# The 72 expert tiles written out on every engine, and tile rows loaded four ahead

**Trace summary.** The page is one execution under the profiler, slowest core; times in us unless marked ns, Lnnn a source line. Parts: engine busy times, 40 slices in busy tenths (PEclk is TensorE's granted clock), DMA queues, the critical chain, the costliest instruction groups (busy, mean ns, idle before and its releaser), DMA issues.

```text
span 948.2 us, 18285 instructions
## 1 busy us (share of the span) xinstructions
PE 750.4 (79%) x5366; PEld 460.2 (49%) x5367; DVE 585.9 (62%) x2086; ACT 444.6 (47%) x1091; POOL 364.9 (38%) x461
## 2 busy tenths in 40 slices
PE   3679999999999999861599999636767677787783
PEld 1234454545454545331599999613434223455462
DVE  6677787878787887446333333235564488878721
ACT  2016665656575666740466666413554301343431
POOL 6003333626363544654000000167775301245474
PEclk8559999999999999995799999856887888889897
DMA  3651434343444332013122222213324411111120
GB/s 98 126 119 50 92 73 89 99 84 104 81 103 84 90 88 62 19 43 95 54 64 66 65 62 66 72 56 95 105 68 133 170 56 45 52 60 54 43 67 28
DMA packets 77532, 73.05 MB, mean 77 GB/s; under 512 B 15556, under 2 KB 65480, under 8 KB 77288
## 3 DMA queue, kind: packets, MB, share of 16 engines
q1 hardware_dynamic: 65294, 55.73, 22.8%
q0 software_dynamic: 6656, 14.69, 5.1%
q10 hardware_dynamic: 5514, 1.79, 1.3%
HBM read 47.40 MB, written 24.77 MB: 76 GB/s over the span
## 4 chain that ended last, share of the span: by engine, by line
PE 51%; DVE 26%; POOL 8%; issue 6%; ACT 4%; DMA 4%; SPq 1%; ACTq 0%; POOLq 0%; DVEq 0%
PE bank L709 8%; PE bank L875 7%; PE bank L884 7%; PE bank L658 7%; DVE M L1703 4%; PE bank L682 4%; DVE arena L2068 4%; POOL arena L1531 4%; PE bank L1035 3%; PE bank L659 2%; DVE M L1704 2%; DVE M L1701 1%; DMA arena<-k_dram 1%; PE bank L718 1%; DVE M L1707 1%
## 5 line engine op out<-in xcount | busy, mean ns | idle before, releaser
L1186 ACT ACTIVATE arena<-bank 128x512 f32<-128x512 f32 x320 | 188.1, 599 | 126.0 <-PE bank L682 123.6
L658 PE MATMUL bank<-arena 96*128 96x384 bf16 (+3 forms) x512 | 145.0, 323 | 41.2 <-DMA arena<-k_dram 16.4
L1480 POOL TENSOR_SCALAR_AFFINE_SELECT arena<-arena 128x512 f32<-128x512 f32 (+1 forms) x160 | 83.5, 543 | 192.5 <-ACT arena L1186 192.1
L1531 POOL DMA_INDIRECT arena<-ys_dram,yrow x64 | 61.5, 961 | 177.0 <-DMA ys_dram<-arena 159.4
L1701 DVE TENSOR_REDUCE M<-bank 128x1 f32<-128x512 f32 x128 | 87.5, 688 | 61.6 <-PE bank L659 60.2
L682 PE MATMUL bank<-arena 128*128 128x384 bf16 (+3 forms) x512 | 122.3, 301 | 3.8 <-ACT arena L1186 3.4
L658 PEld LDWEIGHTS bank<-arena 96*128 96x128 bf16 x512 | 52.0, 101 | 129.2 <-issue 43.4
L1244 ACT ACTIVATE arena<-bank,arena 128x128 f32<-128x128 f32 x288 | 82.1, 367 | 48.5 <-PE bank L875 48.4
L659 PE MATMUL bank<-mask_a,identb 128*128 128x128 bf16 x512 | 102.8, 232 | 0.0
L709 PE MATMUL bank<-arena,Vaug 128*32 128x512 f32 (+3 forms) x1024 | 94.9, 444 | 0.0
L875 PE MATMUL bank<-arena 128*128 128x128 f32 x576 | 80.1, 283 | 0.1
(11 more groups left out here) (274 smaller groups left out, 1341.9 us busy)
## 6 DMA issues: line engine op xcount, KB each, us to landing
arena<-q_dram SPq DMA_DIRECT2D x96, 64.0 KB
arena<-k_dram SPq DMA_DIRECT2D x84, 64.0 KB
arena<-xs_dram SPq DMA_DIRECT2D x72, 64.0 KB, 1.7
ys_dram<-arena SPq DMA_DIRECT2D x72, 64.0 KB, 1.6
xn_dram<-arena SPq DMA_DIRECT2D x8, 512.0 KB, 3.4
q_dram<-arena SPq DMA_DIRECT2D x24, 128.0 KB, 1.7
k_dram<-arena SPq DMA_DIRECT2D x24, 128.0 KB, 1.8
arena<-key_dram SPq DMA_DIRECT2D x12, 256.0 KB, 3.6
```

What stands on the lines that cost most here:

```text
L658: mm(bk[:, cols:cols + w], QP[buf][0:MROW, h, t * P:(t + 1) * P], KP[buf][0:MROW, h, 0:w], start=True, stop=False)
L1186: A(PR[:, q % 2, k, :], bank[2 + u % 2][:], ACT.Exp, scale=SCALE).then_inc(exps_ready, 1)
L1480: last = g.affine_select(out=x, in_=x, compare_op=ALU.is_ge, fill=0.0, base=0, pattern=[[0, int(x.shape[1])], [1, P]], channel_multiplier=-1)
L1531: g.indirect_dma_start(Y[b % 3][i][:, t, :], None, ys_dram, bass.IndirectOffsetOnAxis(ap=yrow[:, b * T + t, i:i + 1], axis=0)).then_inc(ro ...
```

**Starting point.**

| | before |
|---|---|
| median of 3 runs | 953.7 us (949.77 to 954.64) |
| profiled execution: its time | 950.01 us |
| its span | 948.2 us |
| TensorE busy in the span | 750.4 us (79%) |
| from 470 to 590 us, in four stretches of 30 us: TensorE busy | 30.00, 29.93, 29.99, 29.97 us |
| the same: ScalarE busy | 20.09, 19.53, 19.49, 19.53 us |
| the same: VectorE busy | 11.82, 11.54, 11.82, 11.32 us |
| the same: granted TensorE clock | 1.00 in each |
| instruction queues q8 and q14 | 34 packets with 0.56 MB, 34 packets with 0.28 MB |

**Task.**

```python
logits = xf @ Wg                                   # xf: 4096 x 128
top_vals, top_idx = jax.lax.top_k(logits, 2)
gate_w = softmax(top_vals)
for ei in range(8):
    hdd = gelu(xf @ W1[ei] + b1[ei])               # 128 -> 512
    y = hdd @ W2[ei] + b2[ei]                      # 512 -> 128
    out = out + comb[:, ei:ei + 1] * y
x = layernorm(x + out)
```

**Change tried.** SyncE, TensorE, ScalarE and VectorE run the 72 tiles as straight code, with constants in place of loop registers; the expert and the row of a tile are still read from the table on the chip. `XS` has four buffers with four semaphores in place of two: the load of tile j waits for the transpose of tile j-4, not j-2. The order of the work on TensorE, ScalarE and VectorE is the same.

```diff
-        XS = [at("XS", [D]) for i in range(2)]
+        XS = [at("XS", [D]) for i in range(4)]
...
-            def load_slots(j, buf, first=False):
-                if not first:
-                    sp.wait_ge(slots_turned, j - 1)
-                row = sp.value_load(tableb[0:1, 0, bass.ds(j, 1)], min_val=0, max_val=E * STRIDE - P)
-                sp.dma_start(XS[buf], xs_dram[bass.ds(row, P), :]).then_inc(slots_loaded[buf], 16)
+            def load_slots(j):
+                if j >= 4:
+                    sp.wait_ge(slots_turned, j - 3)
+                row = sp.value_load(tableb[0:1, 0, j:j + 1], min_val=0, max_val=E * STRIDE - P)
+                sp.dma_start(XS[j % 4], xs_dram[bass.ds(row, P), :]).then_inc(slots_loaded[j % 4], 16)
...
-            with sp.Fori(0, TILES // 2 - 3) as i:
-                load_slots(2 * i + 6, 0)
-                store_slots(2 * i + 1, 1)
-                load_slots(2 * i + 7, 1)
-                store_slots(2 * i + 2, 0)
-            for j in range(TILES - 5, TILES):
-                store_slots(j, j % 2)
+            for j in range(4):
+                load_slots(j)
+            for j in range(TILES):
+                if j + 4 < TILES:
+                    load_slots(j + 4)
+                store_slots(j)
...
-            with pe.Fori(0, TILES // 4 - 1) as i:
-                for c in range(2, 6):
-                    slot_transpose(4 * i + c + 2, c % 2)
-                    up(4 * i + c + 1, (c + 1) % 2, (c + 1) % 4)
-                    down(4 * i + c, c % 2)
-            up(TILES - 1, 1, 3)
-            down(TILES - 2, 0)
-            down(TILES - 1, 1)
+            slot_transpose(0)
+            slot_transpose(1)
+            up(0)
+            for j in range(TILES):
+                if j + 2 < TILES:
+                    slot_transpose(j + 2)
+                if j + 1 < TILES:
+                    up(j + 1)
+                down(j)
...
-            with act.Fori(0, TILES // 4 - 1) as i:
-                for c in range(2, 6):
-                    hidden(4 * i + c, c % 2, c % 4)
-                    slots(4 * i + c + 2, c % 2)
+            for j in range(TILES):
+                hidden(j)
+                if j + 2 < TILES:
+                    slots(j + 2)
...
-            with dve.Fori(0, TILES // 4 - 1) as i:
-                for c in range(2, 6):
-                    weights(4 * i + c + 2, c % 4 ^ 2)
-                    bias_down(4 * i + c, c % 2, c % 4)
+            for j in range(2, TILES):
+                if j + 2 < TILES:
+                    weights(j + 2)
+                bias_down(j)
```

More of the change, by code:

```diff
@@ L417, in sequence_stack_kernel @@
         x1_loaded = [sem(f"x1_loaded{buf}") for buf in range(2)]
-        slots_loaded = [sem(f"slots_loaded{buf}") for buf in range(2)]
+        slots_loaded = [sem(f"slots_loaded{buf}") for buf in range(4)]
         slots_stored = [sem(f"slots_stored{buf}") for buf in range(2)]
@@ L566, in _, with store_slots @@
             sp.wait_ge(pads_stored, 16 * E)
-            def load_slots(j, buf, first=False):
-                if not first:
-                    sp.wait_ge(slots_turned, j - 1)
-                row = sp.value_load(tableb[0:1, 0, bass.ds(j, 1)], min_val=0, max_val=E * STRIDE - P)
-                sp.dma_start(XS[buf], xs_dram[bass.ds(row, P), :]).then_inc(slots_loaded[buf], 16)
-            def store_slots(j, buf):
-                sp.wait_ge(tile_out_ready, j + 1)
[L576 to L584, removed]
-            with sp.Fori(0, TILES // 2 - 3) as i:
-                load_slots(2 * i + 6, 0)
-                store_slots(2 * i + 1, 1)
-                load_slots(2 * i + 7, 1)
-                store_slots(2 * i + 2, 0)
-            for j in range(TILES - 5, TILES):
-                store_slots(j, j % 2)
+            def load_slots(j):
[3 more added lines that the diff above has]
+                sp.dma_start(XS[j % 4], xs_dram[bass.ds(row, P), :]).then_inc(slots_loaded[j % 4], 16)
+            def store_slots(j):
+                sp.wait_ge(tile_out_ready, j + 1)
+                sp.dma_start(ys_dram[j * P:(j + 1) * P, :], YS[j % 2]).then_inc(slots_stored[j % 2], 16)
+            for j in range(4):
[4 more added lines that the diff above has]
+                store_slots(j)
             for buf in range(2):
@@ L860, in _, with slot_transpose, up, down @@
             pe.wait_ge(slots_ready, B)
-            def slot_transpose(j, buf, first=False):
-                pe.wait_ge(slots_loaded[buf], 8 * (j - buf) + 16)
-                if not first:
+            def slot_transpose(j):
+                pe.wait_ge(slots_loaded[j % 4], 16 * (j // 4 + 1))
+                if j >= 2:
                     pe.wait_ge(slots_copied, j - 1)
-                tr(bank[6 + buf][:, 0:P], XS[buf], identf[:]).then_inc(slots_turned, 1)
-            def up(j, buf, ring, first=False):
+                tr(bank[6 + j % 2][:, 0:P], XS[j % 4], identf[:]).then_inc(slots_turned, 1)
+            def up(j):
                 pe.wait_ge(slots_copied, j + 1)
                 pe.wait_ge(own_ready, j + 1)
-                if not first:
+                if j >= 2:
                     pe.wait_ge(gelu_ready, j - 1)
                 for f in range(FC):
-                    last = mm(bank[buf][:, f * P:(f + 1) * P], own[ring][:, f * P:(f + 1) * P], XST[buf], start=True, stop=True)
+                    last = mm(bank[j % 2][:, f * P:(f + 1) * P], own[j % 4][:, f * P:(f + 1) * P], XST[j % 2], start=True, stop=True)
                 last.then_inc(hidden_ready, 1)
-            def down(j, buf, first=False):
-                e = pe.value_load(tableb[0:1, 1, bass.ds(j, 1)], min_val=0, max_val=E - 1)
+            def down(j):
+                e = pe.value_load(tableb[0:1, 1, j:j + 1], min_val=0, max_val=E - 1)
                 pe.wait_ge(gelu_ready, j + 1)
-                if not first:
+                if j >= 2:
                     pe.wait_ge(tile_out_ready, j - 1)
                 for f in range(FC):
-                    last = mm(bank[2 + buf][:, 0:D], HT[buf][:, f * P:(f + 1) * P], w2[:, bass.ds(e, 1), f, :].rearrange("p o d -> p (o d)"),
+                    last = mm(bank[2 + j % 2][:, 0:D], HT[j % 2][:, f * P:(f + 1) * P], w2[:, bass.ds(e, 1), f, :].rearrange("p o d -> p (o d)"),
                               start=(f == 0), stop=(f == FC - 1))
@@ L1231, in _, with slots, hidden @@
             act.wait_ge(table_ready, 1)
-            def slots(j, buf, first=False):
+            def slots(j):
                 act.wait_ge(slots_turned, j + 1)
-                if not first:
+                if j >= 2:
                     act.wait_ge(hidden_ready, j - 1)
-                A(XST[buf], bank[6 + buf][:, 0:P], Cp).then_inc(slots_copied, 1)
-            def hidden(j, buf, ring, first=False):
+                A(XST[j % 2], bank[6 + j % 2][:, 0:P], Cp).then_inc(slots_copied, 1)
+            def hidden(j):
                 act.wait_ge(hidden_ready, j + 1)
-                if not first:
+                if j >= 2:
                     act.wait_ge(tile_out, j - 1)
                 for f in range(FC):
-                    last = A(HT[buf][:, f * P:(f + 1) * P], bank[buf][:, f * P:(f + 1) * P], ACT.Gelu_apprx_tanh,
-                             bias=own[ring][:, F + f:F + f + 1])
+                    last = A(HT[j % 2][:, f * P:(f + 1) * P], bank[j % 2][:, f * P:(f + 1) * P], ACT.Gelu_apprx_tanh,
+                             bias=own[j % 4][:, F + f:F + f + 1])
                 last.then_inc(gelu_ready, 1)
             act.wait_ge(experts_loaded, LOADED_A)
[L1249 to L1254, removed]
-            with act.Fori(0, TILES // 4 - 1) as i:
-                for c in range(2, 6):
-                    hidden(4 * i + c, c % 2, c % 4)
-                    slots(4 * i + c + 2, c % 2)
-            hidden(TILES - 2, 0, 2)
-            hidden(TILES - 1, 1, 3)
+            slots(0)
+            slots(1)
+            for j in range(TILES):
+                hidden(j)
+                if j + 2 < TILES:
+                    slots(j + 2)
             def x2_norm(b, buf):
@@ L1954, in expert_of, with weights, bias_down @@
             def expert_of(j):
-                return dve.value_load(tableb[0:1, 1, bass.ds(j, 1)], min_val=0, max_val=E - 1)
-            def weights(j, ring, first=False):
-                if not first:
+                return dve.value_load(tableb[0:1, 1, j:j + 1], min_val=0, max_val=E - 1)
+            def weights(j):
+                if j >= 4:
                     dve.wait_ge(gelu_ready, j - 3)
                     dve.wait_ge(tile_out_ready, j - 3)
-                v.tensor_copy(own[ring], w1[:, bass.ds(expert_of(j), 1), :].rearrange("p o f -> p (o f)")).then_inc(own_ready, 1)
-            def bias_down(j, buf, ring, first=False):
+                v.tensor_copy(own[j % 4], w1[:, bass.ds(expert_of(j), 1), :].rearrange("p o f -> p (o f)")).then_inc(own_ready, 1)
+            def bias_down(j):
                 dve.wait_ge(tile_out, j + 1)
-                if not first:
```

(21 more changed lines are left out.)

**Estimate beforehand.** The prediction took TensorE to set the expert stage's pace, with its loop turns on the chain. It summed 953.7 - 9.5 (turns, at most) + 1.5 (code fetching) = 945.7 us, with 8 chances in 10 between 939 and 955 us.

**After the run.** New time over old: 0.9956, so close to no change.

The changed kernel takes 948.74 us (median of 20 runs), the kernel before 953.18 us in the same comparison: ratio 0.9956, 95% interval 0.9937 to 0.9974, a gain of 4.4 us. One execution of each was profiled: the span fell from 948.2 to 942.7 us. From the first to the last up product the stage shrank by 4.3 us, as these answers on the up products' line show; from the last up product to the first gather both kernels take 5.6 us.

What follows compares the result with a forecast made beforehand.

Steps and rivals of the forecast that it cites:

- The likeliest class: Whole kernel: faster by over 0.5%, chance 0.62, against 0.22 for within 0.5% and 0.16 for slower by over 0.5%.
- the turns of the loops cost about 9.5 us at most: Expert stage, TensorE's chain: a loop turn loses about 0.56 us; straight code saves 17 x 0.56 = 9.5 us at most.
- VectorE's gap of 1.2 us at each turn: Expert stage, VectorE: it shows the same turn as a gap of about 1.2 us, but off the chain.
- the loads and stores stay behind TensorE: Expert stage: loads and stores do not set the pace; TensorE waited for rows once, 0.8 us, at the start.
- nothing to 1 us: Expert stage: price of the four row buffers and the load issued two tiles earlier, taken alone.
- the load "issued two tiles earlier": Expert stage, row loads: with four buffers, takes away no wait the chain holds; together priced at nothing to 1 us.
- fetching straight code costs 1.5 us: Expert stage: straight code must be fetched where the loop's body was run again; 1.5 us allowed for that.

**Why the gain was half of what was predicted.**

The prediction was 945.7 us from 953.7, a gain of 8.0 us; measured were 948.74 from 953.18 us, 4.4 us. The direction and the range (939 to 955 us) held, but the range was wide enough for no change too. The likeliest class, faster by over 0.5%, did not come: the gain is 0.44%, with an interval of 0.26 to 0.63%.

**The main cause.** Writing the loops out is worth 8.3 us in the expert stage if the rows come in time, and the change gives 3.4 us of it back because tile rows now reach TensorE late. The stage, from the first to the last up product, took 144.3 us before and 140.0 us after. With one thing different in the changed kernel, the rows issued two tiles earlier by SyncE, it took 136.0 us, and the whole kernel 0.9883 of the time before (0.9833 to 0.9933). Of the 4.0 us between, 0.6 us are a start at a lower clock in the one trace; the rest, 3.4 us, are the late rows.

**That the turns of the loops cost about 9.5 us at most: near in size, wrong in engine.** The estimate of 0.56 us a turn on 17 turns stands beside 8.3 us measured. But it was put down to TensorE's own branch, and VectorE's gap of 1.2 us at each turn was called off the chain. It was on it. At nearly every turn VectorE's copy of a tile's weights ended only 0.07 us before TensorE began to multiply by them, so a copy that came half a microsecond late held TensorE up. With rows early and SyncE straight, loops on VectorE and ScalarE alone cost 5.6 us, a loop on TensorE alone 4.0 us, all three 6.4 us (each less the slower start), or 0.38 us a turn. The other 1.9 us of the 8.3 went with SyncE's loop, which the estimate did not name. That the size came out near was luck in part: the change happened to write out SyncE's loop too.

**That the loads and stores stay behind TensorE: wrong, twice.** Before the change, SyncE's loop issued a load and a store for each of two tiles every 4.06 us, with hardly a wait: 2.03 us a tile, the very pace of the stage. It was a second limit beside the turns. With SyncE alone straight, and the four row buffers, the stage took 144.0 us, as before, so these were worth 0.3 us at most there, within the "nothing to 1 us" at which the buffers were priced. With the other three straight and SyncE's loop kept, it took 152.9 us and the kernel got slower (1.005, 1.0014 to 1.0085). With rows issued as in the change, only both together gained. That TensorE had waited for rows once told nothing of the slack: at 1.89 us a tile the rows were due sooner.

And the load "issued two tiles earlier" was earlier only by the buffers' rule. SyncE's program runs in order, and in the changed kernel the load of tile j+5 stood behind the store of tile j, which waits for that tile's bias sum; in the kernel before, the load of tile j+6 stood there. So a load left 2.1 us before its transpose (median), against 2.3 us in the kernel before, with 1.7 us to landing.

**That fetching straight code costs 1.5 us: the term that was mis-sized, 3.4 us, and by another way.** No row stood behind the 1.5 us. TensorE itself was not held up by the fetching of its code: with early rows its tiles keep 1.89 to 1.95 us although the same 45 and 44 packets of code come in. What suffers is the rows. From 470 to 600 us the changed kernel fetched 11 packets on the instruction queue q8, of 0.18 MB together, and 11 of its loads landed after 2.0 to 2.5 us instead of 1.7, each issued within 0.4 us of such a packet's start; the loops fetched one such packet and had one such load. With early rows, and loops on ScalarE and VectorE alone, q8 also had 11 packets in that stretch and 12 loads took 2.0 to 2.7 us; with early rows and a loop on TensorE alone, q8 had one packet (the other instruction queue, q14, still 11), and two loads were slow. So the slow landings go with q8's packets, that is with TensorE's straight code. That the packets themselves delay the rows is the nearest reading of this; by what means they would is not shown.

In sum: 8.3 us of loops, less 3.4 us of late rows, less 0.6 us of a slower start, is the 4.3 us by which the stage shrank in its one trace, beside a gain of the medians of 4.4 us (2.5 to 6.0 by the interval).

**What to carry to other kernels.**

When loops are written out, ask of each engine what its own pace is without the loop and how much slack it has left at the new pace of the engine that sets it; here two limits, SyncE's loop and the turns of the three others, nearly coincided, and taking away either one alone gained nothing. How early a load leaves was decided here by where it stood in SyncE's program, behind which wait, and not by the number of buffers: look at the time from issue to use. Straight code brings transfers of its own (22 packets in 130 us instead of two), so loads that were just in time may need more lead than before. A wait that the profile calls "issue" and that comes at each turn right behind another engine's work can be a wait for that engine.

**What the runs showed of the hardware.**

- The issue of a DMA by SyncE, 0.33 us as a rule, took 0.78 us at one slow landing of the changed kernel and 1.18 us at one with SyncE's loop kept. Loads of 64 KB beside such issues landed after 2.0 to 3.0 us instead of 1.7.
- Code came in packets of 16 KB on q8 (11 with 0.18 MB) and of 8 KB on q14 (11 with 0.09 MB). q8's packets grew with TensorE's straight code (34 to 45 in the span), q14's with that of the others. The Trainium skill, "Runtime: NRT & Kernel Launch", section "Instruction fetch mechanics", has blocks of 16 KB, 256 instructions each, fetched ahead, and says that crossing into the next is "mostly hidden". The trace agrees for the engine that runs the code: with rows issued early TensorE's distances stay at 1.89 to 1.95 us. The rows were late beside those packets, at 3.4 us in all.
- The same section of the Trainium skill says that a taken branch out of the blocks at hand forces a fetch. Here the loops turned 16 times in 130 us with one packet on each code queue, so what a turn cost was no fetching: VectorE's gap before the copy rose from 0.63 to 1.12 us at a turn where it alone with ScalarE looped.
